# Feed-forward bias added by VectorE in fp32 instead of by TensorE, in a fused state-space and feed-forward layer on eight cores

## The diff under test

The two bias matmuls of each feed-forward tile are gone, and with them the three-part bias, its masks and the matrix of ones. VectorE adds a full fp32 copy of the bias (`bias`, the same row in all partitions) as it moves the product from PSUM to `ffs`, 512 columns at a time. Statistics are taken from `ffs`, and ScalarE normalises `ffs` in place. The banks are free for the next tile when the second addition is done (`v_f`), where they were free after the normalisation. The matrix of indices, `iota_d`, lies in `db` now.

```diff
--- before.py
+++ after.py
@@ -136,18 +136,15 @@
         db = sb("db", [128, 3 * NW], F32)
         onesT = sb("onesT", [128, T], F32)
         ident = sb("ident", [128, 128], BF16)
-        ones128 = sb("ones128", [128, 128], BF16)
-        bias3 = sb("bias3", [128, DM], BF16)
+        bias = sb("bias", [128, DM], F32)
         cwsb = sb("cwsb", [128, 48], F32)
         cbsb = sb("cbsb", [128, 16], F32)
         xst = sb("xst", [128, 32], F32)
         dst = sb("dst", [128, 32], F32)
         sm = sb("sm", [128, 4 * 5 * 18], F32)
         mhalf = sb("mhalf", [128, 1], F32)
-        iota_d = sb("iota_d", [128, 128], F32)
         iota8 = sb("iota8", [128, 8], F32)
         iota2d = sb("iota2d", [128, 8], F32)
-        pmask = sb("pmask", [128, 3], F32)
         idxf = sb("idxf", [128, 1], F32)
         idxk = sb("idxk", [128, 1], F32)
         idxTf = sb("idxTf", [128, 8], F32)
@@ -163,9 +160,9 @@
         ps = ctx.enter_context(nc.psum_tensor("ps", [128, 8 * 512], F32))
 
 
+        iota_d = db[:, 0:128]
         stg = [h[:, 0:2048], h[:, 2048:4096], ffs[:, :]]
         x0 = xh.bitcast(F32)
-        brow = hn.bitcast(F32)
 
 
         ws_in = [sem("ws_in%d" % i) for i in range(NS)]
@@ -195,7 +192,7 @@
 
         v_c = sem("v_c")
         v_gum = sem("v_gum")
-        v_bias = sem("v_bias")
+        v_f = sem("v_f")
         v_conv = sem("v_conv")
         v_dbu = sem("v_dbu")
         v_xs = sem("v_xs")
@@ -299,7 +296,7 @@
                 if it == 0 and t >= 1:
                     e.wait_ge(a_xt, xt_done(0, t - 2))
                 if it > 0 and t == 0:
-                    e.wait_ge(a_ff, 8 * (it - 1))
+                    e.wait_ge(v_f, 8 * (it - 1))
                 if it > 0 and t >= 2:
                     e.wait_ge(a_xt, xt_done(it, t - 2))
                 for k in range(8):
@@ -317,7 +314,7 @@
                         e.wait_ge(v_h, 2 * (4 * it + g))
                 else:
                     if g == 0:
-                        e.wait_ge(a_ff, 8 * it)
+                        e.wait_ge(v_f, 8 * it)
                     if g >= 2:
                         e.wait_ge(v_h, 2 * (4 * it + g - 1))
                 if it == 0 and g == 0:
@@ -354,22 +351,18 @@
                 if it < NIT - 1 and g == 0:
                     e.wait_ge(v_h, 2 * (4 * it + 4))
                 if g >= 1:
-                    e.wait_ge(a_ff, 2 * c)
+                    e.wait_ge(v_f, 2 * c)
                 if c == 0:
                     e.wait_ge(wf_in, 128)
-                    e.wait_ge(v_bias, 7)
                 for k in range(8):
                     for hf in range(2):
-                        e.matmul(bank(b + hf),
-                                 hnT[:, (g % 2) * DM + k * 128:(g % 2) * DM + (k + 1) * 128],
-                                 wf_sb[:, k * DM + hf * 512:k * DM + hf * 512 + 512],
-                                 start=(k == 0), stop=False)
-                for hf in range(2):
-                    i = e.matmul(bank(b + hf), ones128[:, :],
-                                 bias3[:, hf * 512:(hf + 1) * 512], start=False, stop=True)
+                        i = e.matmul(bank(b + hf),
+                                     hnT[:, (g % 2) * DM + k * 128:(g % 2) * DM + (k + 1) * 128],
+                                     wf_sb[:, k * DM + hf * 512:k * DM + hf * 512 + 512],
+                                     start=(k == 0), stop=(k == 7))
                 i.then_inc(pe_ff, 1)
 
-            e.wait_ge(v_c, 5)
+            e.wait_ge(v_c, 4)
             for t in range(-1, 4):
                 x_tile(0, t)
 
@@ -386,7 +379,7 @@
                     if m == 0:
                         e.wait_ge(a_xt, 5 * (it + 1))
                         if it == NIT - 1:
-                            e.wait_ge(v_c, 6)
+                            e.wait_ge(v_c, 5)
                     if m >= 3:
                         e.wait_ge(v_conv, 32 * it + 2 * (m - 3) + 2)
                     b = U_BANK[m % 3]
@@ -549,9 +542,20 @@
                 e.tensor_copy(slot(hnT, g % 2, DM), bank16(6 + g % 2)).then_inc(v_th, 1)
 
             def ff_stats(it, g):
+                c = 4 * it + g
                 b = ff_bank(it)
-                e.wait_ge(pe_ff, 4 * it + g + 1)
-                stats(4, 4 * it + g, bank(b), bank(b + 1))
+                f = slot(ffs, g % 2, DM)
+                e.wait_ge(pe_ff, c + 1)
+                if c == 0:
+                    e.wait_ge(bias_in, 16)
+                if c >= 2:
+                    e.wait_ge(v_o, c - 1)
+                for hf in range(2):
+                    e.tensor_tensor(f[:, hf * 512:(hf + 1) * 512], bank(b + hf),
+                                    bias[:, hf * 512:(hf + 1) * 512],
+                                    op=ALU.add).then_inc(v_f, 1)
+                e.wait_ge(v_f, 2 * c + 2)
+                stats(4, c, f[:, 0:512], f[:, 512:1024])
 
             def o_sum(it, g):
                 c = 4 * it + g
@@ -601,33 +605,10 @@
                 e.wait_ge(v_gum, 14)
                 step(e.tensor_copy(idxT[:, :], idxTf[:, :]))
 
-            def bias_parts():
-
-                e.wait_ge(bias_in, 16)
-                hi, mid = slot(hnT, 0, DM), slot(hnT, 1, DM)
-                e.tensor_copy(hi, brow[:, :]).then_inc(v_bias, 1)
-                e.wait_ge(v_bias, 1)
-                e.tensor_tensor(brow[:, :], brow[:, :], hi,
-                                op=ALU.subtract).then_inc(v_bias, 1)
-                e.wait_ge(v_bias, 2)
-                e.tensor_copy(mid, brow[:, :]).then_inc(v_bias, 1)
-                e.wait_ge(v_bias, 3)
-                e.tensor_tensor(brow[:, :], brow[:, :], mid,
-                                op=ALU.subtract).then_inc(v_bias, 1)
-                e.tensor_scalar(bias3[:, :], hi, pmask[:, 0:1], None,
-                                op0=ALU.mult).then_inc(v_bias, 1)
-                e.wait_ge(v_bias, 5)
-                e.scalar_tensor_tensor(bias3[:, :], mid, pmask[:, 1:2], bias3[:, :],
-                                       op0=ALU.mult, op1=ALU.add).then_inc(v_bias, 1)
-                e.wait_ge(v_bias, 6)
-                e.scalar_tensor_tensor(bias3[:, :], brow[:, :], pmask[:, 2:3], bias3[:, :],
-                                       op0=ALU.mult, op1=ALU.add).then_inc(v_bias, 1)
-
             xz0 = xnT[0][:, :].rearrange("p (c w) -> p c w", w=W)
             xz1 = xnT[1][:, :].rearrange("p (c w) -> p c w", w=W)
             e.memset(mhalf[:, :], -0.5).then_inc(v_c, 1)
             e.memset(onesT[:, :], 1.0).then_inc(v_c, 1)
-            e.memset(ones128[:, :], 1.0).then_inc(v_c, 1)
             e.memset(xz0[:, :, 0:1], 0.0).then_inc(v_c, 1)
             e.wait_ge(g_iota, 3)
             e.tensor_single_scalar(ident[:, :], iota_d[:, :], 0.0,
@@ -635,9 +616,6 @@
             for t in range(-1, 4):
                 x_stats(0, t)
             gumbel()
-            for j in range(3):
-                e.tensor_single_scalar(pmask[:, j:j + 1], iota2d[:, 0:1], float(j),
-                                       op=ALU.is_equal).then_inc(v_gum, 1)
 
             for it in range(NIT):
                 for g in range(4):
@@ -652,10 +630,7 @@
                     taps(it, 4 * g + 2)
                     taps(it, 4 * g + 3)
 
-                if it == 0:
-                    e.wait_ge(v_gum, 18)
-                    bias_parts()
-                else:
+                if it > 0:
                     for g in range(4):
                         h_turned(it - 1, g)
                         ff_stats(it - 1, g)
@@ -791,13 +766,11 @@
 
             def ff_norm(it, g):
                 c = 4 * it + g
-                b = ff_bank(it)
                 e.wait_ge(g_l[4], 4 * c + 4)
-                if c >= 2:
-                    e.wait_ge(v_o, c - 1)
+                f = slot(ffs, g % 2, DM)
                 for hf in range(2):
-                    e.activation(slot(ffs, g % 2, DM)[:, hf * 512:(hf + 1) * 512],
-                                 bank(b + hf), AF.Identity, bias=st(4, c, 17, 18),
+                    e.activation(f[:, hf * 512:(hf + 1) * 512], f[:, hf * 512:(hf + 1) * 512],
+                                 AF.Identity, bias=st(4, c, 17, 18),
                                  scale=st(4, c, 15, 16)).then_inc(a_ff, 1)
 
             def exp_a(i):
@@ -913,7 +886,7 @@
             def load_bias():
                 e.wait_ge(v_gum, 15)
                 e.indirect_dma_start(
-                    brow[:, :], None, bff,
+                    bias[:, :], None, bff,
                     bass.IndirectOffsetOnAxis(idxB[:, 0:1], 0)).then_inc(bias_in, 16)
 
             def load_wo(k):
```

## What the kernel has to compute

```python
def _L0_ffn_ref(x, W, b, logits, u):
    gumbel = -jnp.log(-jnp.log(u))
    idx = jnp.argmax(jax.nn.log_softmax(logits) + gumbel)
    return jnp.einsum('btd,de->bte', x, W[idx]) + b[idx]     # W: 8 x 1024 x 1024, b: 8 x 1024

# x: 16 x 2048 x 1024, fp32
x = x + _layernorm(attn(_layernorm(x), W_in, conv_w, conv_b, W_dt, A_proj, B_proj, C_proj, W_out))
x = x + _layernorm(_L0_ffn_ref(_layernorm(x), W, b, logits, u))
```

## Where the time went without the edit

| | |
|---|---|
| time, median of 3 runs | 2776.87 us (2776.63 to 2779.95) |
| span of the profiled execution, slowest core | 2790.5 us |
| spans of the other cores | 2770.6 to 2783.2 us |
| TensorE busy | 2634.7 us, 94% |
| VectorE busy | 1228.7 us, 44% |
| ScalarE busy | 600.7 us, 22% |
| GpSimd busy | 406.8 us, 15% |
| chain that ended last | PE 85%, DMA 7%, DVE 3% |

### One profiled run, no edit

The page is one execution under the profiler, slowest core; times in us unless marked ns, Lnnn a source line. Parts: engine busy times, 40 slices in busy tenths (PEclk is TensorE's granted clock), DMA queues, the critical chain, the costliest instruction groups (busy, mean ns, idle before and its releaser), DMA issues.

```text
span 2790.5 us, 37725 instructions; the slowest of 8 cores (2770.6 to 2790.5 us)
## 1 busy us (share of the span) xinstructions
PE 2634.7 (94%) x13384; PEld 1292.0 (46%) x13384; DVE 1228.7 (44%) x1833; ACT 600.7 (22%) x846; POOL 406.8 (15%) x867
## 2 busy tenths in 40 slices
PE   5798999999977999999999999999999999999996
PEld 4243464444633445444464445544455444644442
DVE  5036361563613545346361653536444463525524
ACT  5322133101430003310133001420024100331001
POOL 2112231221211100011010110111010110101102
PEclk9899999999988999999999999999999999999998
DMA  9999998999699563354624545255533545235430
GB/s 162 212 236 218 191 200 169 241 206 203 128 158 206 188 196 104 108 181 151 196 84 136 175 158 174 84 159 169 186 114 107 168 160 189 94 121 168 150 113 31
DMA packets 119286, 446.05 MB, mean 160 GB/s; under 512 B 14018, under 2 KB 14018, under 8 KB 116672
## 3 DMA queue, kind: packets, MB, share of 16 engines
q1 hardware_dynamic: 95152, 352.92, 39.1%
q0 software_dynamic: 23952, 90.71, 21.8%
HBM read 487.62 MB, written 58.72 MB: 196 GB/s over the span
## 4 chain that ended last, share of the span: by engine, by line
PE 85%; DMA 7%; DVE 3%; issue 1%; another core or an unknown queue 1%; ACT 1%; POOL 1%; SPq 0%; DVEq 0%; ACTq 0%; POOLq 0%
PE ps L452 15%; PE ps L413 14%; PE ps L439 14%; PE ps L429 14%; PE ps L462 8%; PE ps L331 8%; PE ps L395 7%; PE ps L363 4%; DMA wr<-s_w 2%; DMA ffs<-wst 2%; DMA wr<-wst 2%; DMA xh<-x 1%; DVE xs L515 1%; DVE xs L682 1%
## 5 line engine op out<-in xcount | busy, mean ns | idle before, releaser
L413 PE MATMUL ps<-ud,wr 128*128 128x512 bf16 x2048 | 466.2, 385 | 61.4 <-DMA wr<-s_w 28.1
L429 PE MATMUL ps<-dy,wr 128*128 128x512 bf16 x2048 | 466.6, 381 | 19.1 <-DMA wr<-s_w 10.2
L439 PE MATMUL ps<-dy,wr 128*128 128x512 bf16 x2048 | 466.6, 381 | 6.7 <-DMA wr<-s_w 6.7
L452 PE MATMUL ps<-xh,wr 128*128 128x512 bf16 x2048 | 459.5, 379 | 6.8 <-POOL xh L934 6.7
L413 PEld LDWEIGHTS ps<-ud,wr 128*128 128x128 bf16 x2048 | 200.9, 99 | 309.2 <-issue 86.0
L429 PEld LDWEIGHTS ps<-dy,wr 128*128 128x128 bf16 x2048 | 201.0, 98 | 264.7 <-issue 26.3
L439 PEld LDWEIGHTS ps<-dy,wr 128*128 128x128 bf16 x2048 | 201.2, 98 | 251.6 <-issue 12.6
L452 PEld LDWEIGHTS ps<-xh,wr 128*128 128x128 bf16 x2048 | 198.8, 98 | 245.5 <-issue 11.0
L673 DVE TENSOR_TENSOR db<-ps,ud 128x512 f32<-128x512 f32 x128 | 88.2, 689 | 487.2 <-PE ps L439 487.2
L395 PE MATMUL ps<-xnT,wr 128*128 128x258 bf16 x2048 | 235.4, 274 | 1.3 <-ACT xnT L772 1.3
L462 PE MATMUL ps<-xnT,wr 128*128 128x512 bf16 x1024 | 234.0, 380 | 0.0
(11 more groups left out here) (92 smaller groups left out, 1823.9 us busy)
## 6 DMA issues: line engine op xcount, KB each, us to landing
wr<-s_w SPq DMA_DIRECT2D x488, 512.0 KB, 3.9
wr<-wst POOLq DMA_DIRECT2D x136, 512.0 KB, 13.9
s_w<-wr SPq DMA_DIRECT2D x56, 512.0 KB, 13.1
h<-x SPq DMA_DIRECT2D x32, 512.0 KB, 5.7
o<-h SPq DMA_DIRECT2D x32, 512.0 KB, 5.6
x<-x SPq DMA_DIRECT2D x26, 512.0 KB, 5.1
s_w<-wst POOLq DMA_DIRECT2D x24, 512.0 KB, 15.6
h<-wst SPq DMA_DIRECT2D x11, 1024.0 KB, 20.8
```

What stands on the lines that cost most here:

```text
L413: i = e.matmul(bank(DT_BANK[m % 4]), wt(n, k), mt(ud, k), start=(k == 0), stop=(k == 15))
L429: i = e.matmul(bank(A_BANK[m % 3]), wt(n, k), mt(dy, k), start=(k == 0), stop=(k == 15))
L439: i = e.matmul(bank(B_BANK[m % 3]), wt(n, k), mt(dy, k), start=(k == 0), stop=(k == 15))
L452: i = e.matmul(bank(C_BANK[m % 3]), wt(n, k), mt(xh, k), start=(k == 0), stop=(k == 15))
```

## Measured

Faster: a run takes 0.52% less time than it did.

The changed kernel takes 2763.67 us (median) where the kernel before took 2776.87 us before the prediction. Measured side by side, its time is 0.9948 of the kernel before, 95% interval 0.9932 to 0.9964: 14.4 us less, between 10 and 19. The forecast was 2759.5 us, 17 us less, with a range of 2754 to 2767.

The account below looks back on a forecast made before the run. The prediction took TensorE, busy 94% of the span, to bound the kernel. The loop's 10.5 us and the tail's 6.7 us made about 17 us less, hence 2759.5 us, range 2754 to 2767.

Parts of the forecast that it names:

- 12.0 us for the loop: Feed-forward tiles inside the loop: 28 tiles, each saving a bias pair's 0.43 us of TensorE, give 12.0 us.
- the 3.4 in dispute: Loop: 3.4 us from eight tiles near TensorE's wait for weights may be waited away; about half was counted.
- A bias pair costs 0.43 us of TensorE: Feed-forward tiles: bias pair starts at 1810.69, next tile's matmuls at 1811.12, so removing it saves 0.43 us per tile.
- The eight early tiles: Eight loop tiles before or around TensorE's wait for weights; 3.4 us in dispute; losing all, with half the tail, gives 2765.
- The forecast let TensorE stand only around 800 us: Between 500 and 800 us TensorE works 297.06 of 300 us; it stands only around 800 us, DMA engines at 0.96.
- The additions cost nothing in the loop: Loop: VectorE's two additions of about 0.69 us per tile cost nothing, since it waits for TensorE and normalisation has spare time.
- The rival in the forecast: Loop: VectorE's 1.4 us per tile delays normalisation and exponentials by 1 us for 28 tiles, giving 2787; slower had chance 0.02.
- In the tail the earlier release lets tiles two and three start earlier: Tail: tile two starts near 2756.0, tile three near 2765.2, 7.7 us earlier; the tail gives 6.7 us altogether.
- If the shorter wait lifts the last tile to 3.62 us: Tail: a shorter TensorE wait might speed the last tile from 6.55 us to 3.62, giving 3 us more.

## Review

### Why the prediction was right, and where a step of it missed

The main cause of the measured gain is the matmuls that are gone, and the second the earlier release of two PSUM banks in the tail. With only the bias pair taken out of the kernel before, the time fell by 11.4 us (ratio 0.9959, interval 0.9944 to 0.9973). With the whole change, but the banks freed only by ScalarE as before, it fell by 6.9 us (0.9975, 0.9964 to 0.9986). The whole change gave 14.4 us in one comparison (0.9948, 0.9932 to 0.9964) and 17.5 us in another (0.9937, 0.9921 to 0.9952); 17.4 were forecast. The tail's 8.4 us of early release, added to the 6.9, make 15.3, between the two. The forecast's own sum is a little off: 12.0 us for the loop less half of the 3.4 in dispute is 10.3 and not 10.5.

- **A bias pair costs 0.43 us of TensorE, and in the loop all of it comes back: right.** Iterations 3, 4 and 5 went from 327.6 to 325.9 us, 1.7 us for four pairs. The kernel before without the pair, and the changed kernel with its banks freed late, show 325.8 to 325.9 as well. The Trainium skill, "TensorE: Matmul & The Clock Gate", under "Wait — 56ns, not 53.3ns?", gives 215.7 ns from start to start for 512 columns at the higher clock. By estimate two make 0.43 us, and the trace agrees.
- **The eight early tiles, whose gain may be waited away where weights are late, so half of it is counted: open.** Iteration 1 fell by 7.4 us in the first trace (333.71 to 326.35) and by 6.7 in the second, but most of that is the wait of the next point. Compared with the kernel that keeps the pair and has no such wait (327.6 us on seven of eight cores), iteration 1 of the changed kernel takes 326.2 to 326.4 on five cores and 327.9 to 328.0 on three, so up to 1.4 of the 1.7 us arrive, and on three cores nothing. Iteration 2 moved from 369.6 to 368.9, inside its spread between cores.
- **Part of iteration 1's fall was not foreseen at all.** The forecast let TensorE stand only around 800 us. The first feed-forward tile, at some 430 us, waited 1.6 to 5.8 us for its weights before, 0 in the first trace after and 0 to 2.2 in the second. With these loads issued earlier and the bias pair kept, the kernel before took 0.9989 of its time (0.9979 to 0.9999), so the wait is worth some 3 us, with an interval from 0.3 to 6. In the first trace after, the other loads of weights on GpSimd's queue were faster too in that stretch: between 360 and 425 us they took 11.1 to 14.2 us to land (median, by core) for 15.4 to 20.4 before. The pace of these loads differs between executions of one kernel: with the banks freed late it was 11.9 to 18.4 us with waits up to 3.0 on one chip, and 11.1 to 14.3 with waits up to 0.3 on another. But the change may have a share. In the two traces of kernels that still split the bias into three parts at the start (the kernel before, and the same without the pair) all 16 cores waited, 0.6 to 5.8 us; in the five traces of kernels that don't, 14 of 40 cores did, 3.0 us at most. No run takes out the splitting alone, so the cause is not shown.
- **The additions cost nothing in the loop: right.** Iterations are as long with them as in the kernel where pair and additions are both absent. VectorE waited 5.85 us for TensorE before the additions of a tile. The rival in the forecast, that they would delay ScalarE's exponentials until TensorE waits, did not come: an exponential behind the normalisation starts 10.2 us after the start of the feed-forward tile (1791.56 to 1801.75 in the trace after) where it was 9.1 (1821.93 to 1831.05 before), and TensorE has no idle time for it.
- **In the tail the earlier release lets tiles two and three start earlier: right.** The tail fell from 78.3 to 72.4 us, 5.9 us, where 6.7 were forecast. From the start of tile one to that of tile three it took 25.6 us before and 18.1 after, 7.5 us less; the forecast's start times make it 17.8. With the banks freed late the tail took 80.8 us: the release gives 8.4 us, the additions without it cost 4.5 (80.8 against 76.3 with neither pair nor additions), and taking out the pair gave 2.0. The last two of these hold some of the clock: without the pair the last tile took 4.6 to 5.1 us on seven cores, for 6.1 to 6.6 before and 5.1 to 6.0 with the banks freed late.
- **If the shorter wait lifts the last tile to 3.62 us, 3 us more: wrong.** It did lift it on some cores, to 3.61 us, and almost nothing came of it. From the start of the last tile to the start of the last sum it is 12.87 us where the tile took 3.61 us and 12.86 where it took 5.30. With the last tile at 6.55 us it was 12.27 before; less 0.4 for the pair and with 1.4 for the additions that would be 13.3, so 0.4 us of the 3 arrived. VectorE's order puts the sum of tile two ahead of the additions of tile three, and that sum waits for ScalarE:

```profile
2743.97 3.61 PE L359 MATMUL ps<-wf_sb,hnT 128*128 128x512 bf16 x16 [2.21 <-DVE ffs L554]
...
2749.12 1.23 DVE L564 TENSOR_TENSOR h<-h,ffs 128x1024 f32<-128x1024 f32 x1 [3.60 <-ACT ffs L772]
2750.26 1.28 DVE L554 TENSOR_TENSOR ffs<-ps,bias 128x512 f32<-128x512 f32 x2
```

  The matmuls end at 2747.58 and the additions start at 2750.26, 2.7 us later. With that sum behind the additions the same distance fell to 11.18 us on the core with a tile of 3.61 us, and stayed at 12.88 on one with 5.30. Before, a tile went through TensorE, VectorE, GpSimd and ScalarE before the next could start, 13.2 us from tile two to tile three (2759.74 to 2772.94). The release took TensorE out of this round for the last tile: what is left is the chain of VectorE, GpSimd and ScalarE, 7.7 us from one tile's additions to the next (2742.55 to 2750.26).

### What to carry to other kernels

In the steady iterations, where TensorE had hardly a gap, the work taken from it came back in full (1.7 us for four pairs), and the work given to VectorE, which waited for it, cost nothing. Price such work by the distance between starts (0.43 us here) and not by the durations (0.59 us), which overlap. Before counting a gain in a tail, write down each engine's program order: a copy that frees a buffer early shortens the wait of the producer, and then the next limit can be an operation that stands in the copying engine's order and waits for a third engine; here it held the last additions back by 2.7 us. Time that an executing kernel spends waiting for DMA differs from execution to execution, so look at all cores and a second trace before crediting it to a change.

### What the runs showed of the hardware

- GpSimd's one-column operation takes 0.22 us alone and 1.03 to 1.04 us when VectorE's sum of two SBUF operands is running beside it. With VectorE's sum of tile two moved behind the additions of tile three, the sum ran from 2737.09 for 1.20 us and GpSimd's operation from 2737.34 for 1.03; the trace before has the same pair at 2752.81 (1.20) and 2753.05 (1.04). The Trainium skill, "SBUF — State Buffer", under "SBUF: two separate sides", says that VectorE with two SBUF inputs and a GpSimd operation that reads SBUF exclude each other for a whole instruction; the trace agrees.
- The same normalisation by ScalarE takes 774 ns (median) for 512 columns when it reads PSUM, before, and 806 ns when it reads SBUF, after. For the statistics on VectorE the source made no difference: 0.70 and 0.68 us from PSUM, 0.69 and 0.68 from SBUF.
- In the tail, after 6.0 us of idle time, TensorE's 16 matmuls of the last tile took 6.1 to 6.6 us in the kernel before on every core, for 3.6 at the higher level of the clock (granted clock 0.54 over the tile on core 3, so nearly all of it at the lower level). With the bias pair alone taken out they took 4.6 to 5.1 us after 6.0 to 6.4 us of idle time on seven cores, and 6.5 on the eighth. After 2.2 to 3.2 us of idle time in the changed kernel they took between 3.6 (granted clock 1.00) and 5.3 (0.68), differing from core to core. So the idle time ahead of a tile did not by itself fix what clock it got.
